# Mamba block kernel on one Trainium2 core: reordering TensorE's and ScalarE's steps within a unit

### Which function is being tuned?

```
xw = ln_c(x) in 8x8 windows, + pos                 # sequences of 64 steps, 64 channels
x, z = split(xw @ W_in)                            # 128 channels each
u  = silu(causal_conv4(x) + conv_b)
dt, Bm, Cm = split(u @ W_xproj)                    # dt rank 4, 16 states for Bm and Cm
dt = softplus(dt @ W_dt + b_dt)
h[t] = exp(dt[t] * A) * h[t-1] + dt[t] * u[t] * Bm[t]    # 128 channels x 16 states
y[t] = sum over states of h[t] * Cm[t]
out = ((y + u * Dp) * silu(z)) @ W_out;  x = x + out
t = ln_t(x);  logits = t @ gate_w + gate_b         # then the tokens for phase C
```

### What does the change do?

TensorE's program of a unit takes the same steps in another order. Row 3 of the unit before is folded after the conv instead of before the second half of the norm (`norm_end`, `final_end`), and row 2 of the unit before takes the place where row 3 stood; it was the last step of its own unit. Row 1 moves from ahead of `spread_row(3)` to behind the output product and the logits. The gate product (z) goes ahead of `spread_row(3)`, and the skip product ahead of `spread_row(2)`. ScalarE's steps move with them: softplus one tile earlier, B and C, z, the logits and the tokens one or two tiles earlier. No instruction is added or removed in a unit; the fold of the very last row 2 is written out behind the loop.

```diff
--- before.py
+++ after.py
@@ -1077,24 +1077,24 @@
                                     final_end(spot(1, "var2", it, kind))
                                 if t == 4:
                                     silus(i, it, kind, o)
-                                if t == 6 and more:
+                                if t == 5 and more:
                                     act.wait_ge(dt_stored[i], 16 * it + 16 * i)
                                     act.wait_ge(dtu_stored[i], 16 * it + 16 * i)
                                     softplus_start(spot(i, "pre", it, kind))
-                                if t == 7 and more:
+                                if t == 6 and more:
                                     softplus_end(o + 1)
-                                if t == 9 and more:
+                                if t == 8 and more:
 
                                     act.wait_ge(bt_spread, row_no(i, 0, it) - 1)
                                     act.wait_ge(rows_stored[1 - i], 16 * it)
                                     move(spot(i, "xp", it, kind), rows[1 - i][:], rows=4 * NS)
-                                if t == 12 and more:
+                                if t == 10 and more:
                                     act.wait_ge(yz_ready, o - 1)
                                     move(spot(i, "z", it, kind), gate[1 - i][:])
-                                if t == 14 and finals:
+                                if t == 12 and finals:
                                     act.wait_ge(lg_stored, 16 * (it - 1))
                                     move(spot(1, "lgp", it, kind), lg[:], ACT.Identity, rows=2 * EC, bias=b_gate[:])
-                                if t == 15 and finals:
+                                if t == 14 and finals:
                                     act.wait_ge(tok_stored, 32 * (it - 1))
                                     move(spot(1, "tok", it, kind), tok[:])
 
@@ -1282,13 +1282,14 @@
                             more = not (kind == LAST and i == 1)
                             norms = i == 0 and kind != LAST
                             finals = i == 1 and kind != FIRST
+                            first = kind == FIRST and i == 0
                             spread_row(0, i, it)
                             if norms:
                                 norm_start(spot(0, "xc", it, kind), it + 1)
                             if finals:
                                 final_start(spot(1, "xc2", it, kind))
-                            if not (kind == FIRST and i == 0):
-                                fold_row(3, tile_no(i, 15, it) - UNIT)
+                            if not first:
+                                fold_row(2, tile_no(i, 11, it) - UNIT)
                             if norms:
                                 norm_end(spot(0, "var", it, kind), it + 1)
                             if finals:
@@ -1296,22 +1297,25 @@
                             spread_row(1, i, it)
                             if more:
                                 conv(spot(i, "conv", it, kind), 1 - i, it + i)
+                            if not first:
+                                fold_row(3, tile_no(i, 15, it) - UNIT)
+                            if more:
                                 strip(spot(i, "pre", it, kind), w_dt_full[:], u[1 - i])
+                            skip_start(i, unit_no(i, it))
                             spread_row(2, i, it)
-                            skip_start(i, unit_no(i, it))
                             if more:
                                 strip(spot(i, "xp", it, kind), wx2[:], u[1 - i], rows=slice(0, 4 * NS))
                             fold_row(0, tile_no(i, 3, it))
-                            fold_row(1, tile_no(i, 7, it))
-                            spread_row(3, i, it)
                             if more:
                                 gate_in(spot(i, "z", it, kind), 1 - i)
+                            spread_row(3, i, it)
                             if i == 0 and kind != FIRST:
                                 out_proj(spot(0, "out", it, kind), unit_no(0, it) - 1)
                             if finals:
                                 final_products(spot(1, "lgp", it, kind), it - 1)
+                            fold_row(1, tile_no(i, 7, it))
+                            if finals:
                                 transposes(spot(1, "tok", it, kind))
-                            fold_row(2, tile_no(i, 11, it))
 
                         norm_start(START.index("xc"), 1)
                         norm_end(START.index("var"), 1)
@@ -1321,6 +1325,7 @@
                         strip(START.index("xp"), wx2[:], u[0], rows=slice(0, 4 * NS))
                         pe.wait_ge(moved, START.index("xp") + 2)
                         turns(unit)(pe)
+                        fold_row(2, tile_no(1, 11, N))
                         fold_row(3, tile_no(1, UNIT - 1, N))
                         out_proj(spot_final("out"), unit_no(1, N))
                         final_start(spot_final("xc2"))
```

### What does the profiler show before the change?

How to read it: one execution, slowest core, us unless ns; L and a number is a source line. 1 busy time by engine, 2 the same in 40 slices (tenths; PEclk the granted TensorE clock), 3 DMA queues, 4 the chain that set the end, 5 groups by cost and what they waited for, 6 DMA issues and landing times. The chain is left out here.

```text
span 9758.0 us, 102749 instructions
## 1 busy us (share of the span) xinstructions
PE 6743.3 (69%) x30290; PEld 2778.7 (28%) x30290; DVE 6949.3 (71%) x7923; ACT 4390.8 (45%) x5988; POOL 5336.3 (55%) x2619
## 2 busy tenths in 40 slices
PE   6888888888866666666666666666666666666644
PEld 3444444444431211212111221112112111211133
DVE  3555555555548888888888888888888888888833
ACT  1222222222225555565565565555556555555500
POOL 0000000000018888888888888888888888888700
PEclk8888888888877777777777777777778777777766
DMA  0000000000015444545544554454445455444454
GB/s 19 20 18 18 20 20 16 20 20 18 18 60 177 162 162 170 179 160 172 182 160 164 174 175 161 170 179 162 161 170 181 162 171 179 162 162 170 146 149 137
DMA packets 494003, 1202.18 MB, mean 123 GB/s; under 512 B 166501, under 2 KB 168713, under 8 KB 493705
## 3 DMA queue, kind: packets, MB, share of 16 engines
q1 hardware_dynamic: 493449, 1201.14, 36.7%
q0 software_dynamic: 512, 0.53, 0.0%
HBM read 943.43 MB, written 231.21 MB: 120 GB/s over the span
## 5 line engine op out<-in xcount | busy, mean ns | idle before, releaser
L983 POOL TENSOR_TENSOR b_h<-b_h,b_ct 128x896 f32<-128x896 f32 x1792 | 3704.9, 2086 | 888.6 <-DVE b_h L1140 879.7
L1140 DVE TENSOR_TENSOR_SCAN b_h<-b_a,b_h 128x448 f32<-128x448 f32 x3584 | 3678.0, 1073 | 572.5 <-ACT b_a L1068 560.2
L1068 ACT ACTIVATE b_a<-b_dts,decay 128x441 f32<-128x441 f32 x3584 | 2212.8, 629 | 1318.0 <-DVE b_h L1140 1303.4
L1251 PE MATMUL b_y<-b_h,fold 128*32 128x512 f32 (+1 forms) x7168 | 1076.5, 734 | 1100.8 <-POOL b_h L983 1100.8
L1130 DVE TENSOR_TENSOR b_h<-b_dus,b_b 128x896 f32<-128x896 f32 x1344 | 1434.4, 1067 | 494.6 <-PE b_b L1243 447.9
L990 POOL MEMSET b_seq<- 128x938 f32 x2 | 1.7, 880 | 2768.0 <-POOLq L768 2768.0
L1243 PE MATMUL b_b<-b_rows,spread_b 16*128 16x512 f32 (+1 forms) x1792 | 741.0, 835 | 583.3 <-DVE b_h L1130 581.7
L472 DVE TENSOR_TENSOR a_xg<-a_xn,a_pb 128x784 f32<-128x784 f32 x512 | 495.9, 969 | 629.4 <-PE a_pb L586 629.4
L971 POOL TENSOR_TENSOR b_h<-b_dus,b_bt 128x896 f32<-128x896 f32 x448 | 932.6, 2082 | 13.3 <-DMA b_dus<-d_dtu 10.5
L595 PE MATMUL a_pa<-a_xg,w_exp 128*128 128x512 f32 (+1 forms) x2048 | 927.3, 580 | 0.0
L1251 PEld LDWEIGHTS b_y<-b_h,fold 128*32 128x32 f32 x7168 | 222.0, 130 | 1780.0 <-POOL b_h L983 1311.5
(11 more groups left out here) (209 smaller groups left out, 8506.9 us busy)
## 6 DMA issues: line engine op xcount, KB each, us to landing
b_bt<-d_rows SPq DMA_DIRECT2D x448, 448.0 KB, 6.1
b_ct<-d_rows SPq DMA_DIRECT2D x448, 448.0 KB, 3.8
b_dts<-d_dt SPq DMA_DIRECT2D x448, 448.0 KB, 5.8
b_dus<-d_dtu SPq DMA_DIRECT2D x448, 448.0 KB, 5.6
d_dt<-b_dt SPq DMA_DIRECT2D x112, 448.0 KB, 2.5
d_dtu<-b_soft SPq DMA_DIRECT2D x112, 448.0 KB, 2.7
b_seq<-b_seq SPq DMA_DIRECT2D x112, 234.0 KB, 4.5
a_x<-in_x SPq DMA_DIRECT2D x64, 392.0 KB, 3.2
```

Source lines behind the costliest of these rows:

```text
L983: nc.gpsimd.tensor_tensor(hh[t][:], hh[t][:], ct[t // 4 % 2][:], ALU.mult).then_inc(hc_done, 1)
L1068: a(steps(bank(aa, k)), steps(half(dts[t % 4], k)), ACT.Exp, scale=decay[:, t % 4, t // 4:t // 4 + 1]).then_inc(a_done, 1)
L1140: v.tensor_tensor_scan(half(hh[t], k), bank(aa, k), half(hh[t], k), 0.0, ALU.mult, ALU.add).then_inc(h_done, 1)
L1251: last = mm(yy[32 * b:32 * b + 32, lo:hi], fold[:], hh[4 * row + b][:, lo:hi], start=False, stop=(row == 3))
```

### What were the times without the change?

| | us |
|---|---|
| median of 3 runs (lowest to highest) | 9768.39 (9766.92 to 9772.43) |
| the profiled execution, its span | 9759.82, 9758.0 |
| VectorE busy in the span | 6949.3 (71%) |
| TensorE busy | 6743.3 (69%) |
| GpSimd busy (phase B only) | 5336.3 (55%) |
| ScalarE busy | 4390.8 (45%) |
| from 3000 to 9400 us: VectorE, GpSimd busy | 5298.98, 5201.98 |
| from 3000 to 9400 us: TensorE, ScalarE busy | 4071.73, 3707.98 |
| granted TensorE clock there | 0.77 |
| VectorE waiting there for ScalarE's decay, for TensorE's spread B | 550.7, 440.3 |

### What was expected?

The prediction took VectorE's waits in phase B, caused by TensorE's order, as the limit, with GpSimd's 888.6 us idle time capping the gain. It summed 9768 - 818 + 60 = 9010 us, range 8830 to 9300 us.

### Did it help?

Change in run time: -6.6%.

| | median of four runs, us (lowest to highest) | ratio of the changed kernel to the one before |
|---|---|---|
| before | 9770.41 (9766.92 to 9785.86) | |
| after | 9129.68 (9115.77 to 9156.53) | 0.9345, 95% interval 0.9321 to 0.9368 |

The change takes 641 us off, 6.55%. The profiled executions have spans of 9758.0 and 9129.4 us, 629 us apart.

The account below looks back on a forecast made before the run.

Parts of the forecast that it names:

- The bound and its reason: Phase B: VectorE's 1067 us idle over 112 units comes from TensorE's order, not load; GpSimd's 888.6 us idle caps gain.
- Wait for the decay: VectorE's idle time ahead of scans, for ScalarE's decay: 90% of 560.2 us goes, 504 us.
- Wait for the spread: VectorE's idle time ahead of B products, for TensorE's spread: 70% of 447.9 us goes, 314 us.
- What is given back: GpSimd lags further behind VectorE: later loads, and the row 3 fold delays the gated product; 60 us lost.
- The way to the other side: GpSimd's lag holds the row 2 fold, the 7.11 us wait stays: 9880 us; chance 0.04 slower by over 0.2%.

### Why was the prediction right, and which terms were off?

**The main cause.** Before the change TensorE folded the last row of a unit's states between the two halves of the next unit's norm. That fold needs GpSimd's last product of the unit, ScalarE cannot make the next decay before it has moved the norm product, and VectorE cannot scan without the decay; so the units waited round this loop, up to 7.1 us at one scan, 429 us there in all. Putting the fold of the row before in that place and the last fold behind the conv, and nothing else, brought this to 10 us and the kernel to 9354 us, where the kernel before took 9787 us (ratio 0.956). The rest of TensorE's new order brought it to 9179 us, and ScalarE's earlier steps to 9130 us.

**The bound and its reason.** The prediction said that VectorE's idle time in the scan phase, 1067 us in 112 units, comes from the order of TensorE's program and not from its load. That held: with every product still there, TensorE's idle time ahead of the folds fell from 1101 to 7 us, and VectorE's idle time ahead of scans and B products fell from 1067 to 178 us. The 888.6 us that GpSimd waited for the scans were named as the cap of the gain; 480 us of them went, and GpSimd's idle time ahead of two other products fell by another 166 us, so that line alone was not the whole cap.

**Wait for the decay: 504 us to go.** The wait of 560.2 us fell to 34.2 us, 526 us less. A new wait of 77.5 us at the scans, for GpSimd's B products, took part of its place; the prediction had none for it by name.

**Wait for the spread: 314 us to go.** All of its 447.9 us went, so this term was too small by 134 us. The prediction laid the whole wait to the fold of row 1 ahead of the spread of row 3; that place had 328 us of it, and 117 us were at the first spread of a unit, behind the fold of row 2, which the change moved away from there. It left 30% standing, but in the new order no fold stands directly ahead of a spread that VectorE is waiting for, and TensorE waits for VectorE there. That this wait could be added to the other was right only because the loop was opened by the same change. With the fold of row 3 left ahead of the norm product, and only the steps round the spread of row 3 reordered, 247 us less wait for the spread was answered by 202 us more wait for the decay, and the kernel took 9689 us, 1.0% less than before. With the folds of rows 2 and 3 moved already, the same step was worth 1.9% (9354 to 9179 us).

**What is given back: 60 us.** This is the step that missed: it gave back 60 us for later loads and for a gated product held up by the fold of row 3. Two parts alone cost 286 us. VectorE's gated product waits 176 us more than before for that fold; the prediction saw this wait but gave it at most a third of its size. The reason is the conv ahead of that fold on TensorE, not GpSimd's lag: with the fold ahead of the conv this wait was gone (5.6 us), the wait for the decay was 146 us longer, and the kernel took 9096 us, only 33 us less. The second part was not foreseen: VectorE's 112 norm products, which read two operands from SBUF, took 363 us instead of 253 us, because they met more of GpSimd's instructions: one lay beside GpSimd's work for 2.63 us on average, against 1.35 us before. With one of their operands taken from PSUM, and so with the norm factor left out of the result, they took 1.08 us each and the kernel 8814 us. That GpSimd is idle less does not by itself explain the growth: with only the folds of rows 2 and 3 moved, GpSimd's idle time before its products was already down from 889 to 444 us and the norm products took 257 us. Why they meet more of GpSimd's work in the full order was not isolated.

The two errors have opposite signs. The decay and the spread gave 974 us of wait against 818 us predicted, and some 385 us came back against 60 us (176 for the gated product, 110 for the norm products, 78 for GpSimd's B products, 21 more for loads of dt*u). The forecast of 9010 us lies 120 us under the measured 9130 us, within its range of 8830 to 9300 us. Its closeness is in part luck: with the predicted 818 us and the measured 385 us the sum would have been 9335 us, outside the range.

**The way to the other side.** The prediction's rival, that GpSimd's lag would hold the fold of row 2 as it had held row 3, did not come about: all the folds together waited 6.7 us for GpSimd.

### What carries over to other kernels?

On an engine that works in order, ask of each step what its last input waits for; a step that waits for the slowest engine does not belong ahead of one that another engine is waiting for, if an older piece of the same work can take its place. When several waits lie on one loop round the engines, removing one of the others mostly lengthens the wait that closes the loop (202 of 247 us here), so the closing one must go first, and a wait's total in the profile is not yet its worth. When a new order makes two engines work side by side for longer, look again at the length of each instruction, not only at the idle times: contention can stand in the busy time.

### What did the runs show of the hardware?

In these traces a product on VectorE with both operands in SBUF (128 x 896, f32) did not proceed while GpSimd ran its own SBUF product. In the changed kernel 70 of the 112 norm products took 0.95 us plus the time that GpSimd was busy in them: 3.58 us with 2.62 us of overlap, 4.05 with 3.10, 4.82 with 3.87, 5.18 with 4.23. The wait is not shown as idle time but as a longer instruction. It can go past one instruction of GpSimd (2.09 us): the product of 4.82 us that starts at 6134.42 us stood until two were over. Another 40 norm products lay wholly inside GpSimd's records, and each time one GpSimd instruction beside them took 2.92 to 2.96 us instead of the usual 2.08: VectorE came in between, and GpSimd stood. At 6544 us such a norm product took 2.98 us and the pair beside it 4.96 us instead of 4.14 us. The last two met no GpSimd instruction and took 1.09 us. VectorE's products with one operand in PSUM took 1.06 to 1.09 us on average in every run, however busy GpSimd was.

The Trainium skill, "SBUF — State Buffer", section "SBUF: two separate sides", says that VectorE and GpSimd share a pair of SBUF ports as an exclusive lock held for the whole instruction, and that VectorE needs it when it has two SBUF inputs. These traces agree: 3.40 us with two SBUF operands, 1.08 us with one.
